# A table stage past five tiles, and three expert blocks set among the chains of the last two tiles

## The chip, the core and the metric

The kernel runs on one core of a Trainium2 chip. The core has five engines, each with an instruction queue that runs in order: PE (matrix multiplication and transposes into eight PSUM banks), DVE (vector work), ACT (activation functions and copies), POOL (vector work and indirect transfers, which gather or scatter rows by an index) and SP (here: plain transfers only). They wait for each other with semaphores that the code sets by hand. The metric is the time of one execution on the device, in microseconds, as the median of several runs.

## The reference

A Perceiver layer on 32 sequences of 32 tokens, width 256: cross attention on 257 context rows with 16 heads, differential self attention with 8 pairs of heads, and a mixture of 8 experts of which each token uses 2.

```python
x = x + xattn(layernorm(x), ctx, ctx, mask, ...)   # 16 heads, softmax over 257 keys
x = x + attn(layernorm(x), ...)                    # softmax_0 - diff_weight * softmax_1, rms over all heads
x = x + ffn(layernorm(x), ...)                     # below

# attn, at its end
rms = rsqrt(mean(o * o, axis=(-2, -1)) + eps)
return ((o * rms * norm_w) @ Wo.T + bo) * (1.0 - diff_weight)

# ffn
probs = softmax(xf @ router_w.T)
topv, topi = top_k(probs, 2)
probs = probs * mask_of(topi);  probs = probs / (probs.sum(-1) + 1e-09)
h = silu(einsum('nd,edf->nef', xf, gate_w) + gate_b) * (einsum('nd,edf->nef', xf, up_w) + up_b)
y = einsum('ne,ned->nd', probs, einsum('nef,efd->ned', h, down_w) + down_b)
```

Only the two chosen experts of a token need to be computed.

## The kernel before

The 1024 tokens are 8 tiles of 128 (T = 8); a tile is 4 batches of 32 (B = 32 in all). A loop over tiles is a pipeline of three stages: in pass t, `cross` does the cross attention of tile t batch by batch (j = 0 to 3), `attend` does the output projection and the self attention of tile t - 1, and `close` finishes tile t - 2: the second projection, its rms, the third layer norm (xn2), the router's logits, the choice of two experts, a slot number for each choice, and the scatter of (token, gate) entries to `slots` in memory. y0, the sum of x2 and the gated down biases, goes to `out`. Passes 0 and 1 are written out, passes 2 to 7 are a loop on each engine. Then, outside the loop, the last two tiles are finished: the functions are called with T (attend tile 7, close tile 6) and T + 1 (close tile 7).

The experts run over 23 blocks of 128 slots that belong to one expert each. For one block: SP loads 128 entries of `slots` (`load_ids`) and the expert's biases (`load_bias`); POOL gathers the 128 rows of xn2 from memory (`gather`); PE transposes them (`block_rows`), ACT copies them (xgT); PE multiplies by the gate and up weights (`block_gate`, `block_up`), DVE adds biases (`block_gate`, `block_up`) and multiplies by silu from ACT (`block_hidden`); PE transposes (`block_turn`), ACT copies, PE multiplies by the down weights (`block_down`), DVE weighs by the gate (`block_weigh`), and POOL adds the rows to `out` (`add`). All weights of the 8 experts are resident in `arena`; the last expert's lie where the context was and are loaded at the end.

Which expert a block has and where its slots start stands in `table`, made on DVE by `make_table` from the counts of choices. It is made in stages: when some tiles are counted, as many blocks as must be full by then are laid out. Before, stage 0 follows 6 tiles and gives 5 blocks, stage 1 follows 7 tiles and gives 2, the last gives the other 16. A stage needs the matmul `count_choices` on PE; a block of it needs the scatters of those tiles to have landed (`slots_stored`, `last_slots_stored`) before SP may load its ids.

Nothing reorders the instructions: the order on each engine is the order of the calls. Behind the loop it is a list written by hand for each engine, in which calls for tiles T and T + 1 alternate with calls for blocks 0 to 5; from block 5 or 6 on a loop in the generating code repeats one pattern. An instruction that waits holds everything behind it on its engine. PE reads a block's weight address with `block_weights`, a load into a register.

## Time and profile before

| | before |
|---|---|
| median of 3 runs | 518.05 us (517.75 to 520.04) |
| profiled execution | 515.0 us |
| its span | 513.3 us |
| PE busy | 463.7 us, 90% of the span |
| DVE busy | 292.3 us, 57% |
| ACT busy | 202.6 us, 39% |
| POOL busy | 189.0 us, 37% |

The profile is one execution. In it a busy share is a mean over the whole span, so it must be read by stretches. The table of tenths on the page cuts the span in 40 slices of 12.8 us; the windows do the same for stretches of one's own choice. In the timeline a row stands for one or some instructions of a line, with their start, the time that they take and, in brackets, how long the engine sat idle before them and what released it. In names of tiles numbers are left out; `work` is one buffer that holds most of the blocks' rows, `qT` holds the biases of a block at the end.

### The profile page before, as it was taken

How to read it: one execution, taken by the hardware profiler on the slowest of the kernel's cores; microseconds unless marked ns; L12 is line 12 of the kernel's file. 1: busy time of each engine (PE TensorE's matmuls, PEld its weight loads, DVE VectorE, ACT ScalarE, POOL GpSimd, SP SyncE). 2: the span in 40 equal slices, each digit the busy share in tenths (PEclk: the TensorE clock that was granted, in tenths of full speed). 3: DMA queues.
4: the chain of work that ended last, by engine and by line, in shares of the span. 5: the costliest groups of instructions: out<-in, count | busy, mean ns of one | idle time of the engine just before them, and what ended most of it. 6: DMA issues, size and time to landing. Idle time of an engine off the chain costs nothing.

```text
span 513.3 us, 11452 instructions
## 1 busy us (share of the span) xinstructions
PE 463.7 (90%) x3580; PEld 316.5 (62%) x3580; DVE 292.3 (57%) x1020; ACT 202.6 (39%) x567; POOL 189.0 (37%) x299
## 2 busy tenths in 40 slices
PE   7899999999999999999999993687967999999992
PEld 7467676776776775776776772354534555556651
DVE  5354445667667668668568568566673344344440
ACT  0255555555454554554554551143131222222220
POOL 5121143154154253253353343333341543343422
PEclk9799999999999999999999996589997999999997
DMA  8503604015405115115110121222434545555531
GB/s 266 186 23 103 230 22 161 26 34 122 73 31 160 35 32 163 30 45 153 27 51 10 41 66 37 93 65 70 82 72 102 134 126 124 125 131 126 123 73 20
DMA packets 37229, 46.10 MB, mean 90 GB/s; under 512 B 7896, under 2 KB 29408, under 8 KB 37200
## 3 DMA queue, kind: packets, MB, share of 16 engines
q1 hardware_dynamic: 31936, 39.55, 25.7%
q0 software_dynamic: 4928, 6.05, 7.8%
q8 instruction: 15, 0.25, 0.2%
q10 hardware_dynamic: 336, 0.14, 0.1%
q14 instruction: 14, 0.11, 0.1%
HBM read 39.78 MB, written 6.03 MB: 89 GB/s over the span
## 4 chain that ended last, share of the span: by engine, by line
PE 71%; DVE 9%; issue 8%; POOL 6%; DMA 2%; ACT 1%; POOLq 1%; DVEq 0%
PE bank L712 10%; PE bank L863 9%; PE bank L726 9%; PE bank L891 6%; PE bank L872 6%; PE bank L793 6%; PE bank L808 4%; PE bank L974 3%; PE bank L826 2%; PE bank L882 2%; DVE attT_bd L1463 2%; PE bank L769 2%; PE bank L964 2%; PE bank L914 2%; PE bank L992 2%
## 5 line engine op out<-in xcount | busy, mean ns | idle before, releaser
L1349 DVE CUSTOM_DVE_ANT_0 work<-bank,mask_add 128x257 f32<-128x257 f32 x128 | 49.7, 424 | 63.8 <-PE bank L793 63.4
L1209 ACT ACTIVATE work<-work,s_min 128x257 f32<-128x257 f32 x128 | 64.2, 504 | 37.9 <-DVE s_min L1349 37.9
L712 PE MATMUL bank<-arena,wk 128*128 128x256 f32 x256 | 64.1, 393 | 0.3 <-DMA arena<-in_ctxT 0.3
L565 POOL DMA_INDIRECT out<-work,ids x23 | 36.5, 1587 | 65.5 <-DVE work L1449 62.0
L726 PE MATMUL bank<-wv,arena 128*128 128x256 f32 x256 | 60.5, 379 | 0.0
L712 PEld LDWEIGHTS bank<-arena,wk 128*128 128x128 f32 x256 | 46.2, 190 | 10.6 <-issue 3.8
L726 PEld LDWEIGHTS bank<-wv,arena 128*128 128x128 f32 x256 | 48.6, 190 | 6.6
L863 PE MATMUL bank<-arena,work 128*128 x92 | 48.3, 650 | 2.1 <-issue 0.2
L1424 DVE TENSOR_TENSOR work<-bank,qT 128x512 f32<-128x512 f32 x23 | 15.9, 691 | 52.9 <-PE bank L863 52.9
L891 PE MATMUL bank<-arena,work 128*128 x184 | 43.6, 380 | 0.8 <-ACT work L1147 0.8
L891 PEld LDWEIGHTS bank<-arena,work 128*128 128x128 f32 x184 | 34.9, 190 | 15.1 <-issue 11.5
L544 POOL TENSOR_TENSOR spread<-same_query,p_inv 128x128 f32<-128x128 f32 x32 | 12.8, 400 | 85.0 <-DVE p_inv L1358 84.9
L872 PE MATMUL bank<-arena,work 128*128 x92 | 43.4, 594 | 0.0
L808 PE MATMUL bank<-ident,work 128*128 128x128 f32 x256 | 39.5, 278 | 0.0
L607 POOL TENSOR_TENSOR q_bd<-qk,head_mask 128x1024 f32<-128x1024 f32 x15 | 28.4, 1912 | 21.9 <-ACT qk L1176 21.9
L808 PEld LDWEIGHTS bank<-ident,work 128*128 128x128 f32 x256 | 30.0, 143 | 9.9 <-issue 7.5
L1142 ACT ACTIVATE work<-work 128x512 f32<-128x512 f32 x23 | 14.5, 630 | 50.0 <-DVE work L1424 50.0
L555 POOL DMA_INDIRECT work<-expert_x,ids x23 | 23.1, 1003 | 29.2 <-DMA ids<-slots 22.4
L1135 ACT COPY work<-bank 128x256 f32<-128x256 f32 x23 | 8.6, 373 | 60.1 <-PE bank L847 60.1
L593 POOL DMA_INDIRECT slots<-entry,slot_u x16 | 16.8, 1052 | 35.2 <-DVE chosen_sum L1534 32.2
L872 PEld LDWEIGHTS bank<-arena,work 128*128 128x128 f32 x92 | 17.2, 190 | 20.1 <-issue 20.1
L863 PEld LDWEIGHTS bank<-arena,work 128*128 128x128 f32 x92 | 17.0, 206 | 19.4 <-issue 19.3
(219 smaller groups left out, 821.3 us busy)
## 6 DMA issues: line engine op xcount, KB each, us to landing
qT<-expert_bias SPq DMA_DIRECT2D x23, 512.0 KB, 3.7
arena<-in_ctxT SPq DMA_DIRECT2D x32, 256.0 KB, 2.8
...
```

Source lines behind the costliest of these rows:

```text
L555: g.indirect_dma_start(out=xg[n % 2], out_offset=None, in_=expert_x, in_offset=bass.IndirectOffsetOnAxis(ap=ids_i[:, n, 0:1], axis=0)).the ...
L565: g.indirect_dma_start(out=out, out_offset=bass.IndirectOffsetOnAxis(ap=ids_i[:, n, 0:1], axis=0), in_=y_rows[n % 2], in_offset=None, comp ...
L607: ins = g.tensor_tensor(q1_bd[:, c, :, :, :], q4[:, c, :, :].unsqueeze(2).to_broadcast([P, BT, HH, S]), head_mask[:, :].unsqueeze(1).unsqu ...
L712: ins = mm(bank[0][:, oc * KM:(oc + 1) * KM], wk[:, c, oc * P:(oc + 1) * P], ctx_b[j][:, c, :], start=(c == 0), stop=(c == DC - 1))
L726: ins = mm(bank[1][:, kt * D:(kt + 1) * D], ctx_b[j][:, c, kt * P:(kt + 1) * P], wv[:, c, :], start=(c == 0), stop=(c == DC - 1))
L793: ins = mm(bank[2 + g % 2][at_s:at_s + 64, 0:K], q_bd[j][at_q:at_q + 32, c, :, :].rearrange("p h q -> p (h q)"), kT[i][at_q:at_q + 32, c, ...
L808: ins = nc.tensor.transpose(bank[4 + c][:, kt * 2 * P + g * P:kt * 2 * P + (g + 1) * P], p_exp[j % 2][:, 2 * c + g, kt * P:(kt + 1) * P], ...
L863: ins = mm(bank[0][:, :], xgT[:, c, :], arena[:, bass.ds(w + c * F, F)], start=(c == 0), stop=(c == DC - 1))
L872: ins = mm(bank[1][:, :], xgT[:, c, :], arena[:, bass.ds(w + (DC + c) * F, F)], start=(c == 0), stop=(c == DC - 1))
L891: ins = mm(bank[4][:, 0:D], hT[:, f, :], arena[:, bass.ds(w + 2 * DC * F + f * D, D)], start=(f == 0), stop=(f == FT - 1))
L1209: a.activation(p_exp[i][:, g, :], s_m[g][:, :], ACT.Exp, bias=s_min[:, g:g + 1], scale=-1.0, accum_out=p_sum[i][:, g:g + 1]).then_inc(exp_ ...
L1349: w.tensor_tensor_reduce(out=s_m[g][:, :], in0=bank[2 + g % 2][:, 0:K], in1=mask_add[:, :], scale=1.0, scalar=BIG, op0=ALU.add, op1=ALU.mi ...
```

## The change

The tables get one stage more: 3 blocks when 5 tiles are counted, 2 more at 6, 2 more at 7, 16 at the end. The loop's last pass is written out as well, and in it PE counts the five tiles (`count_choices` in batch 0), DVE makes the first table (`count_blocks` in batch 1, `stage_table(0)` at the end of it), SP loads the first ids, POOL gathers blocks 0 and 1, and PE and ACT turn the rows of block 0 (`block_rows(0)` in batch 3). Slots and y0 of tile 5 leave the last pass and come right behind it. Behind the loop the calls for blocks 0 to 2 follow the last scores, and the calls for the last two tiles are set between them on every engine.

For that the blocks' buffers move: gathered rows go to two buffers of the mask, xgT to `zeros`, and g, h, u, silu, y and hT to parts of `work` that are free earlier, with new waits on the exponentials and on `spread_ready` for block 0. ACT holds the copy of a block's rows until the up matmuls of the block before are done (`up_ps`). Queries and keys of tile 7 are two halves in two banks (`attend_half`). ACT takes over the last batch's second copy (`pT[1]`). The three parts of the last expert get semaphores of their own.

Three smaller edits act in every pass: the factor 1 - diff_weight is folded into `so` once, so that `close_rms` is one operation; `norm_stats` of x1 stands ahead of x1b; `o1_sq` is squared from the copy and not from the bank, and `close_project` waits for the two separately. Among the steady blocks `block_weights(n + 1)` stands ahead of `block_rows(n + 1)`.

PE behind the scores of the last batch, before: the count, both turns of the last batch (banks 4 and 5), its weighing, the spread and the projections of tiles 6 and 7 stand ahead of block 0's rows.

```order
L793 MATMUL bank3<-kT_odd,q_bd3 64x257 x2
L826 MATMUL bank6<-work,v_rows0 32x64 x16
L947 MATMUL bank1<-bd_r,gatesT 128x256
L71 REGISTER_ALU
L71 COMPARE_AND_BRANCH
L839 MATMUL bank0<-chosen_sum,ones_sq 128x8
L808 MATMUL bank4<-ident,work 128x128 x4
L808 MATMUL bank5<-ident,work 128x128 x4
L826 MATMUL bank6<-work,v_rows1 32x64 x16
L956 MATMUL bank7<-spread,head_dims 64x256 x4
L905 MATMUL bank2<-attT_bd,v1 32x128 x8
```

The same place now, from the rank of the last pass (L959 to L961): L866 is block 0's rows, L882 its gate, L967 the seed of tile 5.

```order
L961 MATMUL bank1<-ident,gates 8x128
L866 MATMUL bank0<-ident,masked 128x128 x2
L826 MATMUL bank5<-ident,work 128x128 x4
L811 MATMUL bank2<-kT_odd,q_bd3 64x257 x2
L811 MATMUL bank3<-kT_odd,q_bd3 64x257 x2
L844 MATMUL bank6<-work,v_rows0 32x64 x16
L826 MATMUL bank4<-ident,work 128x128 x4
L874 TENSOR_LOAD table
L874 ISA x2
L882 ISA
L882 MATMUL bank0<-arena,zeros 128x512
```

Block 0's rows are turned ahead of the last batch's second scores, and its gate stands between the two turns of the last batch; the count is no longer there.

POOL behind the loop, before, from the spread of the last batch (L546): att of tile 6, then the gather of block 0, rms and the two rstd, the gathers of blocks 1 and 2, the queries.

```order
L546 TENSOR_TENSOR spread<-same_query,work 128x4x32
L572 TENSOR_TENSOR s1<-s1,p1_fac 128x512
L575 TENSOR_TENSOR att<-s1 128x256
L555 DMA work<-expert_x,ids 128x256
L579 TENSOR_TENSOR rms<-ms,neg_half 128x1
L581 TENSOR_SCALAR rms<-rms,one_m_dw 128x1
L600 TENSOR_SCALAR rstd<-mv 128x1
L601 TENSOR_TENSOR rstd<-rstd,neg_half 128x1
L586 TENSOR_SCALAR rstd2<-mv2 128x1
L587 TENSOR_TENSOR rstd2<-rstd2,neg_half 128x1
L555 DMA work<-expert_x,ids 128x256 x2
L607 TENSOR_TENSOR q1_bd<-qk1,head_mask 128x1024
```

POOL now, from the same spread (L562): L607 is the scatter of tile 5's slots, L571 the gathers of blocks 3 and 4, L581 the addition of block 0's result.

```order
L562 TENSOR_TENSOR spread<-same_query,work 128x4x32
L588 TENSOR_TENSOR s1<-s1,p1_fac 128x512
L591 TENSOR_TENSOR att<-s1 128x256
L607 DMA slots<-entry,slot_u 10112x2 x2
L614 TENSOR_SCALAR rstd<-mv 128x1
L615 TENSOR_TENSOR rstd<-rstd,neg_half 128x1
L595 TENSOR_TENSOR rms<-ms,neg_half 128x1
L571 DMA mask_i<-expert_x,ids 128x256
L571 DMA masked<-expert_x,ids 128x256
L600 TENSOR_SCALAR rstd2<-mv2 128x1
L601 TENSOR_TENSOR rstd2<-rstd2,neg_half 128x1
L581 DMA out_0<-work,ids 1152x256
```

Blocks 0 to 2 are gathered ahead of these rows; a scatter and two gathers now stand ahead of tile 6's rstd2.

The diff, cut to its core:

```diff
 TA = T - 2
-NSTAGE = [-(-(TOPK * P * t - E * (P - 1)) // P) for t in (TA, TA + 1)] + [NB]
-assert NSTAGE == [5, 7, 23]
+NSTAGE = [-(-(TOPK * P * t - E * (P - 1)) // P) for t in (TA - 1, TA, TA + 1)] + [NB]
+assert NSTAGE == [3, 5, 7, 23]
...
-    with eng.Fori(2, T) as t:
+    with eng.Fori(2, T - 1) as t:
         steps.base, steps.n = (t - 2) * per_tile + before, 0
         body(t, True, True, True)
         assert steps.n == per_tile, (steps.sem, steps.n)
-    steps.base, steps.n = 0, before + (T - 2) * per_tile
+    steps.base, steps.n = 0, before + (T - 3) * per_tile
+    body(T - 1, True, True, True)
+def is_last(t):
+    return isinstance(t, int) and t == T - 1
...
             sp.wait_ge(bias_stored, 16 * BT)
-            sp.wait_ge(batch_ready, B + BT - 1)
-            sp.wait_ge(slots_stored, 16 * TOPK * TA)
+            sp.wait_ge(batch_ready, B)
+            sp.wait_ge(slots_stored, 16 * TOPK * (TA - 1))
             sp.wait_ge(table_ready, 1)
             load_ids(0)
             load_bias(0)
             load_ids(1)
             load_bias(1)
             load_ids(2)
-            store_xn2(TA, last_xn2_stored)
+            sp.wait_ge(v_ps, B)
+            load_expert(E - 1, 1, late_in[1])
+            sp.wait_ge(s_ps, 4 * (B - 1))
+            load_expert(E - 1, 2, late_in[2])
+            store_y0(TA - 1, y0_stored)
+            load_bias(2)
+            sp.wait_ge(slots_stored, 16 * TOPK * TA)
+            sp.wait_ge(table_ready, 2)
             load_ids(3)
-            load_bias(2)
             load_ids(4)
             load_bias(3)
+            store_xn2(TA, last_xn2_stored)
...
+            sp.wait_ge(last_slots_stored, 16 * TOPK)
+            sp.wait_ge(table_ready, 3)
+            load_ids(5)
+            load_ids(6)
+            load_bias(5)
             store_xn2(TA + 1, last_xn2_stored)
-            store_y0(TA, last_y0_stored)
-            sp.wait_ge(last_slots_stored, 16 * TOPK)
...
             def close_rms(t):
                 pool.wait_ge(ms_ready, t - 1)
-                step(g.tensor_tensor(rms[:, :], ms[:, :], neg_half[:, 0:1], ALU.pow))
-                settle(pool)
-                g.tensor_scalar(rms[:, :], rms[:, :], one_m_dw[:, 0:1], None, ALU.mult).then_inc(rms_ready, 1)
+                g.tensor_tensor(rms[:, :], ms[:, :], neg_half[:, 0:1], ALU.pow).then_inc(rms_ready, 1)
             def close_rstd(t):
...
+                if is_last(t):
+                    pool.wait_ge(pads_in, 32 * (1 + T - TA))
+                    pool.wait_ge(xn2_stored, 16 * (TA - 1))
+                    gather(0)
+                    gather(1)
...
+            gather(2)
             spread_batch(T - 1, BT - 1)
             close_att(T)
-            pool.wait_ge(pads_in, 32 * (1 + T - TA))
+            close_slots(T - 1, slots_stored)
+            attend_rstd(T)
+            close_rms(T)
             pool.wait_ge(xn2_stored, 16 * TA)
-            gather(0)
-            close_rms(T)
-            attend_rstd(T)
+            gather(3)
+            gather(4)
             close_rstd(T)
...
+            pool.wait_ge(y0_stored, 16 * (TA - 1))
+            add(0)
             attend_queries(T, 1)
-            gather(3)
+            add(1)
             close_att(T + 1)
-            add(0)
             close_slots(T, last_slots_stored)
-            gather(4)
             close_rms(T + 1)
+            add(2)
             close_rstd(T + 1)
-            add(1)
-            add(2)
-            close_slots(T + 1, last_slots_stored)
             pool.wait_ge(last_xn2_stored, 16)
             gather(5)
+            gather(6)
+            pool.wait_ge(y0_stored, 16 * TA)
...
+            def attend_half(to, w, done):
+                pe.wait_ge(x1T_evac, T)
+                for oc in range(DC):
+                    for c in range(DC):
+                        ins = mm(to[:, oc * P:(oc + 1) * P], w[:, c, oc * P:(oc + 1) * P], xn1T[:, c, :],
+                                 start=(c == 0), stop=(c == DC - 1))
+                ins.then_inc(done, 1)
...
+                    if j == 3 and is_last(t):
+                        pe.wait_ge(k_evac, B)
+                        block_rows(0)
...
+                    if j == 0 and is_last(t):
+                        pe.wait_ge(slots_ready, TA - 1)
+                        pe.wait_ge(o_evac, t * BT - 1)
+                        count_choices()
...
-            pe.wait_ge(slots_ready, TA)
-            pe.wait_ge(k_evac, B)
-            count_choices(bank[0])
             turn(T - 1, BT - 1, 0)
+            pe.wait_ge(table_ready, 1)
+            w = block_weights(0)
+            pe.wait_ge(experts_in, 48 * (E - LATE))
+            pe.wait_ge(late_in[0], 16)
+            block_gate(0, w)
+            close_seed(T - 1)
             turn(T - 1, BT - 1, 1)
+            pe.wait_ge(late_in[1], 16)
+            pe.wait_ge(y0_ready, TA)
+            block_up(0, w)
             weigh(T - 1, BT - 1)
             attend_spread(T)
+            pe.wait_ge(pT1_evac, B)
+            block_rows(1)
+            w_last, w = w, block_weights(1)
+            block_turn(0)
+            block_gate(1, w)
+            pe.wait_ge(slots_ready, TA)
+            pe.wait_ge(o_evac, B)
+            count_choices()
+            block_rows(2)
+            attend_project(T)
             close_weigh(T)
+            block_up(1, w)
...
+            pe.wait_ge(late_in[2], 16)
+            block_down(0, w_last)
+            w_last, w = w, block_weights(2)
+            block_gate(2, w)
             turn_rows(misc, xn1, xn1_ready, T, x1T_ps)
+            block_up(2, w)
+            attend_half(misc, sq, qk1_ps)
+            block_turn(1)
+            pe.wait_ge(count_taken, 2)
+            attend_half(bank[6], sk, k1_ps)
             turn_rows(place(T), xn2, xn2_ready, T - 1, x2T_ps)
-            pe.wait_ge(experts_in, 48 * (E - LATE))
-            pe.wait_ge(late_in, 48 * LATE)
-            block_gate(0, w)
+            attend_v(T)
+            block_rows(3)
             close_route(T)
-            attend_qk(T)
-            block_up(0, w)
-            attend_v(T)
-            block_rows(1)
-            block_turn(0)
+            block_down(1, w_last)
             attend_scores(T)
+            w_last, w = w, block_weights(3)
+            block_rows(4)
+            block_gate(3, w)
+            block_turn(2)
+            block_up(3, w)
             close_rank(T)
...
             w_last, w = w, block_weights(4)
             block_gate(4, w)
+            pe.wait_ge(slots_ready, T - 1)
+            count_choices()
+            block_up(4, w)
+            close_weigh(T + 1)
+            close_project(T + 1)
+            block_turn(3)
+            block_down(3, w_last)
+            turn_rows(place(T + 1), xn2, xn2_ready, T, x2T_ps)
+            block_rows(5)
+            close_route(T + 1)
+            block_turn(4)
+            block_down(4, w)
+            w = block_weights(5)
...
-            block_up(4, w)
-            block_down(3, w_last)
+            block_gate(5, w)
+            pe.wait_ge(slots_ready, T)
+            count_choices()
+            block_up(5, w)
...
+            block_turn(5)
+            for n in range(6, NB):
                 block_gate(n, w)
                 block_up(n, w)
                 block_down(n - 1, w_last)
                 if n + 1 < NB:
+                    w_last, w = w, block_weights(n + 1)
                     block_rows(n + 1)
...
                 act.wait_ge(xgT_ps, n + 1)
-                a.copy(xgT, bank[5][:, 0:D].rearrange("p (c k) -> p c k", c=DC)).then_inc(xgT_evac, 1)
+                if n == 0:
+                    act.wait_ge(pads_in, 32 * (1 + T - TA))
+                else:
+                    act.wait_ge(up_ps, n)
+                a.copy(xgT, (bank[5] if n else bank[0])[:, 0:D].rearrange("p (c k) -> p c k", c=DC)
+                       ).then_inc(xgT_evac, 1)
...
             turn0(B)
-            close_o1(T, bank[2])
-            block_rows(0)
-            attend_x1T(T)
-            close_x2T(T, bank[2])
+            act.wait_ge(pT_ps, 2 * B)
+            a.copy(pT[1][:, :, :], bank[5][:, :].rearrange("p (k n) -> p k n", k=KT)).then_inc(pT1_evac, 1)
+            attend_exp(T - 1)
             block_silu(0)
-            attend_qk(T)
-            close_lg_exp(T)
-            attend_v(T)
             block_rows(1)
             block_turned(0)
...
-            def stage_table(s):
-                first, after = (0, *NSTAGE)[s:s + 2]
+            def read_count(s):
                 whole = s < len(NSTAGE) - 1
                 dve.wait_ge(count_ps, s + 1)
-                step(w.tensor_scalar(count_i[:, :], bank[6 if s else 0][:, 0:E], float(0 if whole else P - 1), None, ALU.add))
+                w.tensor_scalar(count_i[:, :], bank[6][:, D:D + E], float(0 if whole else P - 1), None, ALU.add
+                                ).then_inc(count_taken, 1)
+            def count_blocks(s):
+                dve.wait_ge(count_taken, s + 1)
                 step(w.tensor_scalar(nblocks_i[:, :], count_i[:, :], P.bit_length() - 1, None, ALU.logical_shift_right))
                 step(w.tensor_copy(nblocks[:, :], nblocks_i[:, :]))
                 step(w.tensor_tensor(nblocks[:, :], nblocks[:, :], done[:, :], ALU.subtract))
+            def stage_table(s):
+                first, after = (0, *NSTAGE)[s:s + 2]
                 make_table(first, after)
-                if whole:
+                if s < len(NSTAGE) - 1:
...
+                    if j == 1 and is_last(t):
+                        stage_table(0)
...
-            stage_table(0)
             invert_sums(B, 1)
+            close_y0(T - 1, bank[1])
             close_sums(T)
-            turn1(B)
+            block_gate(0)
+            close_slots(T - 1)
+            block_up(0)
+            pick_heads(B, BT - 1)
+            block_hidden(0)
+            weigh_tail(T)
             close_turn(T)
-            pick_heads(B, BT - 1)
-            dve.wait_ge(o_evac, B)
             finish_weighing(T)
+            read_count(1)
+            count_blocks(1)
+            block_gate(1)
+            stage_table(1)
+            attend_x1(T, x1b_last)
+            block_up(1)
             close_ms(T, bank[2])
-            attend_x1(T, x1b_last)
+            attend_xn1(T)
+            block_hidden(1)
+            block_weigh(0)
             close_x2(T, bank[2], x1b)
-            attend_xn1(T)
+            block_gate(2)
             close_xn2(T)
```

## Rows read from the trace of the kernel before

**Rows 1.** The page's second part: busy tenths and granted clock, 40 slices of 12.8 us.

```profile
PE   7899999999999999999999993687967999999992
...
PEclk9799999999999999999999996589997999999997
```

**Rows 2.** Windows of that span: stretch, its length, busy time (instructions) per engine, clock, DMA, GB/s.

```profile
313.00:336.00 23.00, 12.32 (x77) 7.67 (x78) 12.35 (x47) 3.73 (x8) 8.71 (x14) 0.50 0.20 64
336.00:384.00 48.00, 39.27 (x183) 24.10 (x181) 34.04 (x125) 15.28 (x28) 17.54 (x18) 0.96 0.32 68
384.00:391.00 7.00, 3.11 (x9) 1.99 (x10) 2.06 (x10) 0.96 (x2) 2.53 (x2) 0.51 0.69 121
```

**Rows 3.** Timeline of PE from the loop's end: start us, us, engine, line, operation, count [idle].

```profile
308.90 0.69 PE L947 MATMUL bank<-bd_r,gatesT 8*128 8x256 f32 x2
...
319.37 0.65 PE L826 MATMUL bank<-work,v_rows 128*32 128x64 f32 x16 [4.84 <-DVE work L1568]
...
334.20 2.97 PE L863 MATMUL bank<-arena,work 128*128 x4
...
369.02 0.51 PE L929 MATMUL bank<-wr,xn2T 128*128 128x8 f32 x4
...
374.12 1.98 PE L863 MATMUL bank<-arena,work 128*128 x4 [0.23 <-issue]
...
387.89 0.69 PE L847 MATMUL bank<-ident,work 128*128 128x128 f32 x2 [5.70 <-DMA work<-expert_x,ids]
...
396.23 1.98 PE L863 MATMUL bank<-arena,work 128*128 x4
```

**Rows 4.** Timeline of PE, the gate of the block behind.

```profile
402.42 1.98 PE L863 MATMUL bank<-arena,work 128*128 x4
```

**Rows 5.** Timeline of POOL in the last pass and behind the loop.

```profile
289.86 0.31 POOL L581 TENSOR_SCALAR rms<-rms,one_m_dw 128x1 f32<-128x1 f32 x1 [0.17 <-POOL rms L579]
...
312.44 1.04 POOL L593 DMA_INDIRECT slots<-entry,slot_u  x1 [0.30 <-issue]
...
323.62 1.20 POOL L555 DMA_INDIRECT work<-expert_x,ids  x1 [3.06 <-DMA ids<-slots]
...
340.12 1.91 POOL L607 TENSOR_TENSOR q_bd<-qk,head_mask 128x1024 f32<-128x1024 f32 x1 [4.43 <-ACT qk L1176]
...
381.36 0.97 POOL L593 DMA_INDIRECT slots<-entry,slot_u  x1 [0.30 <-issue]
382.63 0.98 POOL L555 DMA_INDIRECT work<-expert_x,ids  x1 [0.30 <-issue]
```

**Rows 6.** Timeline of POOL, the gather of block 7.

```profile
398.70 0.99 POOL L555 DMA_INDIRECT work<-expert_x,ids  x1 [0.31 <-issue]
```

**Rows 7.** Timeline of the SP queue: loads of the slot entries (ids).

```profile
319.31 0.36 SPq L408 DMA_DIRECT2D ids<-slots  x1
...
388.39 0.33 SPq L408 DMA_DIRECT2D ids<-slots  x1
```

**Rows 8.** Timeline of DVE in the last pass.

```profile
294.85 0.40 DVE L1481 TENSOR_SCALAR xn<-x,mv,rstd 128x256 f32<-128x256 f32 x1
...
295.34 0.43 DVE L1349 CUSTOM_DVE_ANT_0 work<-bank,mask_add 128x257 f32<-128x257 f32 x1
```

**Rows 9.** Timeline of DVE behind the loop.

```profile
313.07 0.15 DVE L1406 TENSOR_SCALAR count_i<-bank 128x8 int32<-128x8 f32 x1
...
316.51 0.16 DVE L1398 TENSOR_SCALAR table<-b_first 128x5 int32<-128x5 f32 x1
...
320.59 1.79 DVE L1463 STREAM_TRANSPOSE attT_bd<-att 32x256 f32<-32x256 f32 x4 [1.36 <-POOL att L575]
...
340.15 2.96 DVE L1649 TENSOR_TENSOR q_bd<-qk,head_mask 128x1024 f32<-128x1024 f32 x1
...
373.10 0.16 DVE L1486 COPY lg<-bank 128x8 f32<-128x8 f32 x1
```

**Rows 10.** The page's fifth part: the blocks' gate additions on DVE.

```profile
L1424 DVE TENSOR_TENSOR work<-bank,qT 128x512 f32<-128x512 f32 x23 | 15.9, 691 | 52.9 <-PE bank L863 52.9
```

236 lines of the change are left out of this document (120 added, 116 removed).

## The prediction

> **What bounds the kernel now.** I read the page's second part first [rows 1]. PE is at nine tenths or more in slices 3 to 24 and again from slice 32, and between them lies a trough of some 90 us in which the granted clock falls too. The windows then size it [rows 2]: from 313 to 336 us PE is busy 12.32 of 23 us at half clock, from 336 to 384 it is busy 39.27 of 48, from 384 to 391 it is busy 3.11 of 7 at half clock. That is 23.3 us of idle, and the 15.4 us of work at the lower level (1.2 GHz) would take 7.7 us less at 2.4: 31 us lie open, and nothing that reorders work can win more. The timeline of PE names the waits in it [rows 3]. The loop's last matmul starts at 308.90. PE then waits 4.84 us for the last batch's second copy, since DVE counts and builds the first table first, from 313.07 to 316.51 and four small steps more [rows 9]. Block 0's gate starts at 334.20. At 387.89 block 5's rows come after 5.70 us of waiting. From block 6 on a block takes 6.19 us (396.23 to 402.42 [rows 3, 4]) without a gap, so everything behind is fixed by when block 7's gate starts, **402.42 us**.
>
> Behind that wait stands a chain through the last tile: scores, softmax, second projection, route, slots, scatter to memory, ids back, gather. The scatter is the dear link: ids of block 0 are fetched 6.87 us after the second scatter starts (312.44 to 319.31), those of block 7 7.03 after (381.36 to 388.39) [rows 5, 7]. From ids to the gather's start it is 4.31 (319.31 to 323.62). From gather to rows it is 5.26 where the scatters stand ahead in the queue (382.63 to 387.89); from gather to the block's gate it is 3.72 where PE did not wait (398.70 to 402.42) [rows 3 to 7].
>
> **The change, part by part.** Passes 2 to 6 of the loop keep their work but for one POOL operation: the scaling of rms (0.31 us and 0.17 ahead of it [rows 5]) is folded into the weights once. PE does not wait there, so I count nothing; at most it would be that 0.5 us in each of five passes, either way.
>
> *The last pass.* The table (count of five tiles, three blocks) now stands on DVE behind xn2 and ahead of the third batch's masks, which before followed at once (294.85, 295.34 [rows 8]). The table proper takes 3.4 us (313.07 to 316.51 with its count, then four steps of 0.2; the three counting steps move elsewhere and hide in an idle stretch). rms and the later x1b give back 0.8, so the masks come 2.6 us later. Between zero and all of that reaches PE; ACT's exponentials, and behind them its copies of x2T and qk, stand after the masks, so I take 1.5. Rows of block 0 and the count cost PE 0.35 each, the seed (0.69 with its load, half that in the stream) leaves. Rows 0 should be there: table at 297.1, ids 0.8 later, gather when POOL has finished the queries at 304.3, rows at about 308.4, when PE asks. Loop end: **+1.9**, 310.8. Range 0 to 3.5. If the rows are late, the last batch's turn and scores stand behind them on PE, and each us costs one.
>
> *From the loop's end to tile 7's turned attention.* PE now has blocks to do, so DVE sets the pace. Two masks, the softmax's three passes and a pick bring it to 314.3 (310.8 and 3.5). Then it holds, in order, up to the second transposition of att: eleven 512-wide passes of blocks 0 to 3 at 0.69 [rows 10], 7.6; two transpositions of 1.79 [rows 9], 3.6; the table for tile 6 with its count, 20 steps of 0.2, 4.1; one softmax and two sums, 4.3; some 17 passes over 256 columns at 0.4 to 0.45 (xn2 takes 0.40 [rows 8]), 7.3; choices, slots and gates in steps of 0.1 to 0.2, 5.2; half of the queries, 1.6. Sum 33.7. That half took 2.96 beside POOL's 1.91 (340.15 and 340.12 [rows 9, 5]), so 1.05 alone; now POOL is a little ahead of it, and I take 1.6 between.
>
> The Trainium skill (SBUF — State Buffer, "Who interferes with whom") says that a DVE operation with two SBUF inputs and a GpSimd operation that reads SBUF exclude each other for a whole instruction; the trace agrees, since 2.96 is 1.91 and 1.05. If the two start together again, the sum by that rule is 1.4 us longer, 508.4 in place of 507.0.
>
> To the 33.7 come waits: 0.6 for exp of tile 6 (now behind both copies on ACT), 1.4 for rstd2 (POOL has gathers 3 and 4 ahead of it), 1.6 for silu of block 2. So attT is ready at **351.7**. The waits may vanish or double: 3.6 either way.
>
> Other new waits I count at nothing: ACT holds the copy of a block's rows until the up matmuls of the block before have read theirs (behind it stand the copies of x1T and of turned rows, all due later), and the up matmuls of block 0 wait 0.9 for y0 of tile 5, inside DVE's time. SP fetches ids 0 to 2 ahead of the last expert's up and down weights, which leave about 1.5 us later and are due only at 315 and 327.
>
> *To block 5's rows.* Slots of tile 6 are ready 2.2 us before that, the second scatter starts at 351.7, ids 7.0 later, gather 3.9 later (between 4.31 and the 3.06 that POOL waited of it [rows 5]), rows 3.7 later (between 2.8, which is 3.72 less the 0.9 from rows to gate, and 5.26): **366.3**. PE has nothing else in that stretch, since route of tile 7, turn 4 and the rest stand behind rows 5: it will idle some 5 us and fall to the lower clock, as it did at 384. This is where the gain goes.
>
> *To tile 7's scatter.* Before, route started at 369.02 and the second scatter at 381.36: 12.3, of which 3.6 passed before DVE came to the logits (373.10 [rows 3, 5, 9]), because a table stood in front. Now it waits for them: 8.7, and 0.7 for the rows at the lower clock. Scatter at **375.7**.
>
> *To block 7's gate.* 7.0 to ids (382.7), 3.9 to the gather (386.6), 4.8 to the gate (between 3.72 and 5.26 with 0.9 and a slow clock behind): **391.4**. Blocks 5 and 6 are done by PE in this time, with one more wait behind the last table.
>
> *The blocks behind.* The same matmuls; the register load of the weights' address moves from behind block_turn to ahead of block_rows. It should hide under block_down. Where short work stood before it, it showed 0.23 (374.12 [rows 3]); if it shows in all 15 blocks, that is 3.5 us.
>
> Sum: 402.42 to 391.4, **11.0 us earlier**. The profiled run took 515.0 us (span 513.3, and 1.7 around it), which gives 504.0; the median of the runs is 518.05, which gives **507.0**.
>
> **Rivals.** *PE stays fed.* If DVE loses its waits and the scatter answers at once, the chain is 7.5 us quicker: no waits on DVE (3.6), rows and gate at their shortest (2.8 and 3.72 in place of 3.7 and 4.8: 2.0), nothing lost in the loop (1.9). The gate starts at 384 and the time is 499.6; the floor, with PE never idle, is 371. For it: 31 us lie open. Against it: two round trips through memory follow each other and nothing in the order fills them.
>
> *POOL's order holds the chain.* Gathers 0 and 1 stand ahead of batch 30's spread, gathers 3 and 4 ahead of rstd2. Each waits for ids that SP fetches only after a scatter. If ids take the 7 us of the scatter in place of 3.9, both places wait 3 us, and the chain moves by 6: 513. For it: POOL waited 3.06 for ids in its first gather [rows 5]. If block 0's rows come late, PE stands in the loop itself and the change does not do what it says; that has this price too.
>
> *Slower: the clock.* Waits now recur every 3 to 5 us from 310 to 390. Before, PE was at 1.2 GHz from 313 to 336 [rows 2] though it had work. From 308.90 to 402.42 PE has some 62 us of work at full clock (93.5 less the 31 that lie open); in my walk it has 81 us for it, so 19 us of idle time hide as much slow work. It decides from 30 us of work at the lower level (19 and the 11 won); with 40, the time is 528. Against it: from 336 to 384 the granted clock was 0.96 with 8.7 us of gaps, and the work between gaps is now longer.
>
> **How the numbers follow.** The likeliest case, 507.0, has 0.59, and by its own terms 501 to 512. PE fed has 0.20, POOL's order 0.17, the clock 0.04. What a measurement can tell from no change is about 0.5%, 2.6 us: below 515.5 is faster. The first two cases lie below it but for a sliver, so do four fifths of the third (0.14): faster 0.91, same 0.04, slower 0.05 with the clock's 0.04 and the third's last hundredth. The range, 500 to 513, leaves about one in ten on each side.
>
> **What would show it.** Right: the loop's last matmul 1 to 3 us later; block 0's gate near 311.5 us; first table on DVE near 294 to 298; DVE busy over 85% from 314 to 352; PE idle about 5 us ahead of block 5's rows, waiting for a gather; ids of blocks 5 and 7 about 7 us behind their second scatters; a block period of 6.19. Wrong: PE waiting at rows 0 inside the loop for over 1.5 us; ids back much quicker or slower than 7 us; a clock at 0.5 for more than 12 us of the stretch; a period of 6.4.

## The result and the profile after

| | before | after |
|---|---|---|
| median of the runs shown with the result | 517.94 us (517.75 to 520.04, 4 runs) | 504.38 us (503.46 to 505.94, 4 runs) |
| profiled execution, its span | 515.0, 513.3 | 504.1, 502.3 |

The ratio of the times, after to before, is 0.9753, with a 95% interval of 0.9718 to 0.9788: 13.6 us faster by the medians, 10.9 by the two profiled executions, and 507.0 was forecast. The page of the kernel after answers to [rows 1]: PE's trough begins a slice later and has no slice under seven tenths (one of three tenths and two of six before), and three slices of it in place of four have a lower granted clock.

```profile
PE   7899999999899899999999999798777999999991
...
PEclk9799999999999999999999999999768999999997
```

The windows of the same kernel (columns as in [rows 2]) cut the stretch at its kinds of work. Up to 360 us PE works at full clock with some 7 us of gaps; from 360 to 375 it is idle for a quarter of the time and granted 0.61 of its clock.

```profile
313.00:336.00 23.00, 20.22 (x120) 11.32 (x121) 19.67 (x69) 6.90 (x14) 7.57 (x11) 1.00 0.17 53
336.00:360.00 24.00, 20.16 (x119) 12.90 (x117) 19.06 (x72) 8.54 (x17) 10.87 (x11) 0.98 0.26 60
360.00:375.00 15.00, 11.16 (x38) 8.69 (x39) 7.18 (x26) 5.41 (x9) 6.24 (x6) 0.61 0.48 115
375.00:392.00 17.00, 13.55 (x42) 7.30 (x41) 9.65 (x39) 3.13 (x6) 5.58 (x5) 0.87 0.24 60
```

PE's timeline of the kernel after, to be held against [rows 3, 4]. Here and below turn(3), gate(5) or hidden(5) is the call for that block, and ids 7, gather 7 or rows 7 are those of block 7. The rows of block 0 are turned in the loop without a wait (309.99). At 312.05 starts the first turn of the last batch, PE's first matmul behind the last pass; it is called the loop's last turn below. Block 0's gate starts at 312.97 (334.20 before). Then come the waits in small pieces, 2.18 before turn(3), 0.76 before down(3) and 2.06 before block 5's rows, and at 383.63 one of 3.34. Block 7's gate starts at 391.53 (402.42 before), and the next 6.19 later. From block 7's gate to the end of the span it is 110.77 us (110.88 before), so the change works ahead of it.

```profile
309.99 0.38 PE L866 MATMUL bank<-ident,masked 128*128 128x128 f32 x2
...
312.05 0.66 PE L826 MATMUL bank<-ident,work 128*128 128x128 f32 x4
312.97 1.98 PE L882 MATMUL bank<-arena,zeros 128*128 x4 [0.27 <-issue]
...
360.25 1.12 PE L901 MATMUL bank<-ident,work 128*128 128x128 f32 x4 [2.18 <-DVE work L1526]
362.13 3.78 PE L910 MATMUL bank<-arena,work 128*128 x8 [0.76 <-ACT work L1199]
365.70 0.48 PE L942 MATMUL bank<-ident,xn 128*128 128x128 f32 x2
368.24 0.44 PE L866 MATMUL bank<-ident,mask_i 128*128 128x128 f32 x2 [2.06 <-DMA mask_i<-expert_x,ids]
...
383.63 1.12 PE L901 MATMUL bank<-ident,work 128*128 128x128 f32 x4 [3.34 <-DVE work L1526]
384.54 2.79 PE L882 MATMUL bank<-arena,zeros 128*128 x4
...
390.61 0.38 PE L866 MATMUL bank<-ident,mask_i 128*128 128x128 f32 x2
...
391.53 1.98 PE L882 MATMUL bank<-arena,zeros 128*128 x4
```

DVE in the same execution holds the waits of the walk: for the exponential of tile 6 (1.31), for rstd2 (1.47) and for silu of block 2 (1.95; the row names no releaser, but ACT's silu, the row ahead of it, ends at 340.22). At 352.75 it turns tile 7's attention. Behind the last table stand block 5's second bias (381.96) and its product, for which PE's turn at 383.63 waited.

```profile
317.35 0.69 DVE L1538 TENSOR_REDUCE p_sum<-s 128x16 f32<-128x512 f32 x1 [1.31 <-ACT s L1244]
...
337.34 0.41 DVE L1566 TENSOR_SCALAR xn<-x,mv,rstd 128x256 f32<-128x256 f32 x1 [1.47 <-POOL rstd L601]
...
339.58 0.64 ACT L1194 ACTIVATE work<-work 128x512 f32<-128x512 f32 x1
340.30 1.52 DVE L1526 TENSOR_TENSOR work<-work 128x512 f32<-128x512 f32 x1 [1.95 <-issue]
341.75 1.21 DVE L1750 TENSOR_TENSOR q_bd<-qk,head_mask 128x1024 f32<-128x1024 f32 x1
...
352.75 1.77 DVE L1548 STREAM_TRANSPOSE attT_bd<-att 32x256 f32<-32x256 f32 x4
...
381.88 0.17 DVE L1471 TENSOR_SCALAR table<-b_first 128x16 int32<-128x16 f32 x1
...
382.89 0.68 DVE L1526 TENSOR_TENSOR work<-work 128x512 f32<-128x512 f32 x1
```

POOL of that kernel answers to [rows 5, 6]: second scatter of tile 6, gather 5, second scatter of tile 7, gather 7.

```profile
354.62 0.99 POOL L607 DMA_INDIRECT slots<-entry,slot_u  x1 [0.30 <-issue]
...
363.26 1.14 POOL L571 DMA_INDIRECT mask_i<-expert_x,ids  x1 [0.27 <-issue]
...
378.66 0.98 POOL L607 DMA_INDIRECT slots<-entry,slot_u  x1 [0.30 <-issue]
386.21 0.99 POOL L571 DMA_INDIRECT mask_i<-expert_x,ids  x1 [6.57 <-issue]
```

And SP's queue answers to [rows 7], with the ids of blocks 5 and 6 and of block 7.

```profile
360.44 1.44 SPq L420 DMA_DIRECT2D ids<-slots  x2
...
383.63 0.33 SPq L420 DMA_DIRECT2D ids<-slots  x1
```

**Where the two measures of the gain differ.** The loop's last pass starts later after than before. The power for rms in it starts at 290.48, and at 289.12 before, which is 1.36 later.

```profile
290.48 0.57 POOL L595 TENSOR_TENSOR rms<-ms,neg_half 128x1 f32<-128x1 f32 x1 [4.53 <-DVE ms L1553]
```

In the eleven kernels of the experiments that are built on the one after, the same instruction starts between 287.80 and 290.39, and pass 2's is 1.63 us later already (101.83 and 100.20), so the late start is a difference between executions. (The last pass, now written out, takes 37.53 us up to that power in place of 37.77, which is why 1.63 has become 1.36.) From it to block 7's gate the change takes 113.30 us down to 101.05: 12.25 us. For the experiments I use a distance that no start touches, below called the distance: from the loop's last turn on PE to block 7's gate, **79.48 us** in the kernel after (391.53 less 312.05).

### The profile page after: what moved, and what is told of

The parts are those of the page before. It is cut to its first block, busy times and chain, and to the rows that moved or that the text cites. A ratio compares the mean times of both kernels' runs of the same rounds, so it can differ in the third digit from the quotient of the medians.

```text
span 502.3 us, 11370 instructions
## 1 busy us (share of the span) xinstructions
PE 462.2 (92%) x3582; PEld 315.1 (63%) x3582; DVE 294.4 (59%) x1041; ACT 203.7 (41%) x569; POOL 185.5 (37%) x288
## 4 chain that ended last, share of the span: by engine, by line
PE 70%; DVE 12%; issue 8%; POOL 4%; DMA 3%; ACT 1%; POOLq 1%; SPq 0%; DVEq 0%
PE bank L730 10%; PE bank L744 9%; PE bank L882 8%; PE bank L910 7%; PE bank L891 7%; PE bank L811 6%; PE bank L826 4%; PE bank L994 2%; PE bank L844 2%; PE bank L787 2%; DVE attT_bd L1548 2%; PE bank L901 2%; PE bank L984 1%; PE bank L933 1%; PE bank L1022 1%
## 5 line engine op out<-in xcount | busy, mean ns | idle before, releaser
L581 POOL DMA_INDIRECT out<-work,ids x23 | 36.8, 1598 | 51.5 <-DVE work L1534 45.6
L910 PE MATMUL bank<-arena,work 128*128 x184 | 47.5, 404 | 2.3 <-ACT work L1199 2.3
L882 PE MATMUL bank<-arena,zeros 128*128 x92 | 46.6, 630 | 2.0 <-issue 0.3
L910 PEld LDWEIGHTS bank<-arena,work 128*128 128x128 f32 x184 | 36.7, 202 | 15.7 <-issue 11.4
L560 POOL TENSOR_TENSOR spread<-same_query,p_inv 128x128 f32<-128x128 f32 x32 | 12.8, 399 | 85.0 <-DVE p_inv L1425 84.8
L891 PE MATMUL bank<-arena,zeros 128*128 x92 | 43.6, 596 | 0.1
L891 PEld LDWEIGHTS bank<-arena,zeros 128*128 128x128 f32 x92 | 17.0, 190 | 19.7 <-issue 19.7
L811 PE MATMUL bank<-arena,q_bd 32*64 32x257 f32 x256 | 24.5, 400 | 5.2 <-ACT arena L1253 2.8
L607 POOL DMA_INDIRECT slots<-entry,slot_u x16 | 16.7, 1046 | 32.0 <-DVE chosen_sum L1619 29.3
L882 PEld LDWEIGHTS bank<-arena,zeros 128*128 128x128 f32 x92 | 16.5, 199 | 18.2 <-issue 18.2
L1259 ACT COPY v_rows<-bank 128x512 f32<-128x512 f32 x32 | 18.7, 585 | 21.1 <-PE bank L744 21.0
```

Of the source, the lines that this page charges most:

```text
L581: g.indirect_dma_start(out=out, out_offset=bass.IndirectOffsetOnAxis(ap=ids_i[:, n, 0:1], axis=0), in_=y_rows[n % 2], in_offset=None, comp ...
L811: ins = mm(bank[2 + g % 2][at_s:at_s + 64, 0:K], q_bd[j][at_q:at_q + 32, c, :, :].rearrange("p h q -> p (h q)"), kT[i][at_q:at_q + 32, c, ...
L882: ins = mm(bank[0][:, :], xgT[:, c, :], arena[:, bass.ds(w + c * F, F)], start=(c == 0), stop=(c == DC - 1))
L891: ins = mm(bank[1][:, :], xgT[:, c, :], arena[:, bass.ds(w + (DC + c) * F, F)], start=(c == 0), stop=(c == DC - 1))
L910: ins = mm(bank[4][:, 0:D], hT[:, f, :], arena[:, bass.ds(w + 2 * DC * F + f * D, D)], start=(f == 0), stop=(f == FT - 1))
L1259: a.copy(v[i][:, :, :], bank[1][:, :].rearrange("p (k d) -> p k d", k=KT)).then_inc(v_evac, 1)
```

## Experiments

The ratios are to the kernel before, run on the same chip as the experiment. Its medians were 516.19, 515.69, 515.88 and 518.80 in the four sets, so times of different sets are compared by ratio, and by the distance. A distance comes from one trace each, and such traces compare to about 1.5 us (last section): a smaller difference counts only where the rows behind it show where it comes from.

### The edits inside the loop alone

```diff
-step(pow(rms));  rms = rms * one_m_dw        # POOL, each pass
+pow(rms)                                     # and so = so * norm_w * one_m_dw, once
-x1b; norm_stats(x1)
+norm_stats(x1); x1b                          # and o1_sq from o1T
```

> The kernel before with the edits inside the loop alone: the scaling of rms folded into the weights, the statistics of x1 ahead of x1b, the squares from the evacuated copy. My theory (PE sets the pass, these edits lie beside it): the pass stays at 37.77 us and the time at that of the kernel before, within 0.5 us. Rival: the operation on POOL lies on a chain that ends a pass; then each of six passes is about 0.5 us shorter and the time about 3 us less.

Measured: 516.17 us against 516.19, ratio 0.9998 (0.9982 to 1.0013). The power for rms starts at 137.67, 175.44, 213.21, 250.98: a pass of 37.77 as before. The forecast of nothing holds, and the gain lies behind pass 6.

### The first stage behind the loop

```diff
 # last pass: count_choices, count_blocks, stage_table(0),
-#   gather(0), gather(1) and block_rows(0) stand in it
+#   all stand behind it, the gathers behind close_att(T) on POOL
```

> The changed kernel with the first count, table and gathers moved behind the loop, and all else as changed. Chain theory (the chain through tile 7 on DVE sets block 7's gate): the loop ends 1.8 us earlier, block 0's gate comes 7 to 8 us later than 312.97, DVE spends 4 us more ahead of tile 7's softmax, and block 7's gate comes 2 us later (1 to 4.5): about 506.5 us. Rival, PE-bound: the blocks start 6 us later, and so does everything behind: about 510. Rival, the stage in the last pass is the whole gain: about 515.

Measured: 516.73 us, ratio 1.0012 (0.9995 to 1.0029). All of the gain is gone, as the last rival had it; both of my estimates were too low. PE's timeline of this run shows why: block 0's rows, asked for at 315.4, come at 325.92.

```profile
325.92 0.66 PE L865 MATMUL bank<-ident,masked 128*128 128x128 f32 x2 [10.49 <-DMA masked<-expert_x,ids]
```

And its DVE, which has block 0's first bias ahead of tile 5's slots and of all of tile 7's chain, stands still for 12.16 us.

```profile
330.79 0.69 DVE L1503 TENSOR_TENSOR work<-bank,qT 128x512 f32<-128x512 f32 x1 [12.16 <-PE bank L881]
```

From the power for rms (289.36) to block 7's gate (403.69) it is 114.33 us, 13.28 more than after. I had counted a round trip of 7 us and let DVE work in it. Without block 0's rows at the loop's end, the order by hand that weaves block 0 in front of the chains gains nothing. The edits are not two gains that add. What the stage in the last pass is worth without the new order was not run.

### Two microseconds between tile 7's slots and their scatter

```diff
+for _ in range(3):                           # POOL, ahead of the scatter
+    step(rstd = rstd2 ** -0.5)
 close_slots(T + 1, last_slots_stored)
```

> The changed kernel with three dependent powers on one column (about 0.75 us each, 2.2 us in all) on POOL between tile 7's slots and their scatter. Chain theory: scatter, ids, gather 7 and block 7's gate all come later by 1.5 to 2.2 us, 79.5 us from the loop's last turn to that gate become 81 to 81.7; about 506.3 us. Rival, PE's own work or hidden(5) behind the last table sets that gate: 0 to 0.3 us.

Measured: 504.42 us, ratio 0.9773 (0.9750 to 0.9796), so the times can't tell it from the kernel after. By the trace the second scatter is 2.54 us later (69.15 behind the last turn, 66.61 after), ids 7 2.32, gather 7 2.23, and block 7's gate 1.22: the distance is 80.70. Neither theory has that. Gather 7 had a slack of about 1 us, and the next experiment says from what.

Its SP queue tells something else. The table was done at 380.0, SP waited 3.6 us more for the scatter, and the ids went out at 384.32, 4.75 behind the start of the second scatter (379.57): here that is the scatter's time alone.

```profile
384.32 0.33 SPq L420 DMA_DIRECT2D ids<-slots  x1
```

### gate(6) in the wait for hidden(5)

```diff
 block_rows(6)
+block_gate(6, w)
 block_turn(5)
```

> The changed kernel with PE's gate(6) ahead of turn(5), in the 3.3 us that PE waits there for hidden(5). Theory A (PE's own path, turn(5) behind the last table and then gate, up and down at the lower clock, sets block 7's gate): 0.5 to 1.5 us earlier, then rows 7 are what PE waits for. Theory B (the scatter of tile 7, ids and gather 7 set it): no change, within 0.3 us, and PE waits about as long ahead of rows 7 as it won.

Measured: 503.37 us with a wide interval (ratio 0.9786, 0.9737 to 0.9834), so the times decide nothing; the distance is 78.81, 0.67 less. Now PE waits ahead of rows 7:

```profile
387.43 0.44 PE L866 MATMUL bank<-ident,mask_i 128*128 128x128 f32 x2 [2.07 <-DMA mask_i<-expert_x,ids]
...
388.41 1.98 PE L882 MATMUL bank<-arena,zeros 128*128 x4
```

POOL of the same run issued the gather 3.23 us earlier:

```profile
384.20 0.99 POOL L571 DMA_INDIRECT mask_i<-expert_x,ids  x1 [5.93 <-issue]
```

So in the kernel after the rows of block 7 were there at about 386.21 + 3.23 = 389.44, and PE asked for them at 390.61: theory A by 1.17 us, then B. Here the distance shrank by less than 1.17 since gather 7 came 0.44 later (74.60 behind the last turn, 74.16 after). It fits the run before too: 2.23 later less 1.17 is 1.06, and 1.22 was measured.

### Tile 7's tail first

```diff
 block_turn(3)                                # PE
-block_down(3); turn_rows(xn2); block_rows(5)
-close_route(T + 1); block_turn(4); block_down(4)
-close_rank(T + 1); block_gate(5)
+turn_rows(xn2); close_route(T + 1); block_down(3)
+block_turn(4); block_rows(5); close_rank(T + 1)
+block_gate(5); count_choices(); block_down(4)
 # ACT: lg_exp ahead of turned(4), rows(5); DVE: weigh(3) behind gates,
 # weigh(4) behind the last table; POOL: close_slots(T + 1) ahead of add(4)
```

> The changed kernel with tile 7's tail first on every engine: xn2's turn and route ahead of down(3) and of block 5's rows, rank ahead of down(4), the weighings of blocks 3 and 4 behind gates and table, the scatter ahead of add(4). Chain theory: xn2 is turned at 363.5 in place of 365.7, the router's logits reach DVE at 365 in place of 369.1, the second scatter starts at 373 to 374 in place of 378.7, and block 7's gate comes 4.5 us earlier (3 to 5.5): about 499.9 us. Rival, PE-bound (PE's work up to block 7 is what fills the time): no gain, or up to 2 us slower since down(3) and down(4) wait longer.

Measured: 499.69 us, ratio 0.9663 (0.9642 to 0.9684), distance 75.81, 3.67 less. PE of this run turns xn2 at 362.95, which is 51.37 behind its last turn (53.65 after), and finds rows 7 there when it asks:

```profile
311.58 0.66 PE L826 MATMUL bank<-ident,work 128*128 128x128 f32 x4
...
362.95 0.69 PE L942 MATMUL bank<-ident,xn 128*128 128x128 f32 x2 [2.14 <-DVE xn L1566]
...
386.47 0.38 PE L866 MATMUL bank<-ident,mask_i 128*128 128x128 f32 x2
...
387.39 1.98 PE L882 MATMUL bank<-arena,zeros 128*128 x4
```

Same work, another order on four engines, 3.67 us, and an interval that does not meet that of the kernel after: PE was not the bound, and tile 7's tail was behind work that could wait.

### The exponential of tile 6 ahead of a copy

```diff
-pT1 copy; attend_exp(T - 1)                  # ACT, behind the loop
+attend_exp(T - 1); pT1 copy
```

> The changed kernel with one move on ACT behind the loop: the exponential of tile 6's scores ahead of the copy of the last batch's second half, so that DVE does not wait 1.31 us for it. Theory (DVE's order from the loop's end to tile 7's turned attention sets the end): everything behind comes 1.0 to 1.3 us earlier, block 7's gate 78.2 to 78.5 us behind the loop's last turn in place of 79.5, the time about 503.2. Rival (ids and gathers of blocks 3 and 4, or PE, set it): below 0.4 us.

Measured: 501.56 us, ratio 0.9725 (0.9696 to 0.9755), distance 77.72, 1.76 less. This interval overlaps that of the kernel after, so the times show no gain; the trace does. DVE's sums start 3.91 us behind the last turn in place of 5.30: that is the wait. Tile 7's attention is turned 39.56 behind it in place of 40.70. The rest lies within what the clock moves (gate(5) 1.88 in place of 2.53, gate(6) 3.62 in place of 2.79). So in this trace what is late in DVE's list is late at the end; that the two are equal is not shown.

### rstd of tile 6 ahead of gathers 3 and 4

```diff
-gather(3); gather(4); close_rstd(T)          # POOL
+close_rstd(T); gather(3); gather(4)
```

> The changed kernel with rstd of tile 6 ahead of gathers 3 and 4 on POOL. My theory (POOL's order is not on the chain that ends): rstd2 comes 1.1 us earlier, rows 3 about 1 us later, and block 7's gate moves by minus 0.3 to plus 0.8 us: about 504.5 us. Rival of the prediction, POOL's order holds the chain: 1 us or more earlier, below 503.5.

Measured: 505.99 us, ratio 0.9805 (0.9775 to 0.9834), distance 83.42: 3.9 us longer, against both, though the ratio's interval still touches that of the kernel after. About 1.1 of it comes from PE's clock ahead of the edit (gate(1) takes 3.03 in place of 1.88; the runs with gate(6) first and with queries first have that too). The rest I put down to POOL: gather 3 no longer starts before x2's statistics but behind them, at 25.36 us behind the last turn in place of 21.96, and the queries behind it.

```profile
335.12 1.16 POOL L571 DMA_INDIRECT mask_i<-expert_x,ids  x1 [0.27 <-issue]
...
338.92 2.50 POOL L621 TENSOR_TENSOR q_bd<-qk,head_mask 128x1024 f32<-128x1024 f32 x1
```

DVE's hidden(2) then starts 0.2 us behind the queries and ends 0.56 behind them, a pass of 0.68 in 2.85:

```profile
339.13 2.85 DVE L1526 TENSOR_TENSOR work<-work 128x512 f32<-128x512 f32 x1 [3.23 <-ACT work L1194]
```

So turning POOL's order round for gathers 3 and 4 does not help; in this trace it costs.

### Tile 7's queries first

```diff
 # PE: scores ahead of down(1); ACT: exp of tile 7 ahead of lg_exp
-hidden(2); q_bd half; lg, top; weigh(1); softmax; gates; gate(3); sums   # DVE
+q_bd half; hidden(2); softmax; lg, top; sums; weigh(1); gates; gate(3)
-add(0); attend_queries(T, 1)                 # POOL
+attend_queries(T, 1); add(0)
```

> The changed kernel with tile 7's queries first: POOL's half ahead of add(0), DVE's half ahead of hidden(2), the scores ahead of down(1), softmax ahead of tile 6's choices, its exponential ahead of tile 6's. DVE theory: scores start 2.5 us earlier (343.2 to 340.7), the attention is turned 2.5 us earlier, and block 7's gate comes 1.5 to 3 us earlier: about 502.2 us. Rival (tile 6's slots and third table, which now stand behind tile 7's softmax, set block 5 and with it the end): 0, or up to 1 us slower.

Measured: 505.61 us, ratio 0.9796 (0.9756 to 0.9837), distance 83.51. The scores do start 1.4 us earlier (29.75 behind the last turn, 31.16 after). But weigh(1) had moved behind the sums on DVE, add(1) waits for it on POOL, and close_att of tile 7 stands behind add(1):

```profile
347.36 1.57 POOL L581 DMA_INDIRECT out<-work,ids  x1 [6.67 <-DVE work L1534]
```

An edit on two engines was undone by the queue of a third, which I had not followed. It says nothing on the theory that it was to test.

### Combinations

Exponential, tail and gate(6) first, with tile 7's rank right behind down(3):

> The changed kernel with tile 7's tail first, the exponential of tile 6's scores first, gate(6) ahead of turn(5), and rank of tile 7 right behind down(3). If the gains lie one behind the other on one chain, they add: 1.3 for the exponential, 3.7 for the tail, 0.8 for the rank and 0.5 to 1.2 for gate(6), block 7's gate 73 us behind the loop's last turn (72.3 to 74.5) in place of 79.5, a ratio to the kernel before of 0.961 (0.958 to 0.964). Rival, PE is the bound by now: no more than the tail alone, 75.8 us and 0.966.

Measured: 499.44 us, ratio 0.9678 (0.9653 to 0.9704), distance 75.95: the rival. But PE is not the reason. The second scatter starts 60.24 us behind the last turn (61.90 with the tail alone), and the ids only 7.70 later: the last table, behind block 5's gate on PE and its bias on DVE, is late, since that gate now takes 3.78 us at 1.2 GHz.

The same with queries first and close_att of tile 7 ahead of add(1):

> The one before with tile 7's queries and softmax first too, and close_att of tile 7 ahead of add(1) on POOL, which it stood behind when queries went first alone. DVE theory: tile 7's turned attention comes 2 us earlier again, block 7's gate 71 us behind the loop's last turn (70 to 73), a ratio of 0.957 (0.954 to 0.962). Rival, tile 6's slots or PE set the end: as the one before, 0.961, or worse where queries meet POOL's half.

Measured: 499.27 us, ratio 0.9675 (0.9632 to 0.9717), distance 75.72: no gain. POOL has tile 7's attention 2.5 us earlier, but DVE turns it 2.15 later (41.28 us behind the last turn, 39.13 in the first combination), since y0 of tile 6 stands ahead on DVE and waits for a seed that stands on PE behind rank and down(2); rank waits for gates, which now follow the softmax.

```profile
352.89 0.42 DVE L1630 TENSOR_TENSOR y<-bank,x 128x256 f32<-128x256 f32 x1 [2.23 <-PE bank L967]
353.23 1.77 DVE L1550 STREAM_TRANSPOSE attT_bd<-att 32x256 f32<-32x256 f32 x4
```

So the order of the queries is given up.

The first combination with the last count and table ahead of block 5:

```diff
+count_choices()                              # PE
 block_gate(5)
-count_choices()
-gate(5); count, stage_table(3); weigh(4); up(5)       # DVE
+count, stage_table(3); gate(5); up(5); ...; weigh(4)
-add(4); gather(7)                            # POOL
+gather(7); add(4)
```

> The first combination (exponential, tail, rank and gate(6) first), with the last count ahead of gate(5) on PE, the last table ahead of block 5's bias on DVE, and add(4) behind gather 7 on POOL. Theory: in that combination gate(5) at the lower clock stood ahead of the last count, so ids 7 came 7.7 us behind the second scatter, held by the table; now they come 5 to 5.5 behind it, gather 7 is 2 to 2.5 us earlier, and PE, which has no gap left from block 5's gate on but 0.9 us, becomes the bound: block 7's gate 75 us behind the loop's last turn (74 to 75.5), a ratio of 0.965. Rival, the chain still sets it: 73.5 us, 0.962.

Measured: **497.24 us, ratio 0.9591 (0.9563 to 0.9620)**, distance 75.20. The ids come 5.07 behind the scatter, and from block 5's gate to block 7's PE has one gap, of 0.54 us: PE's own work sets the end now, as expected. The ratio is better than the distance says, and the runs don't tell why (the kernel before had the longest median of the four sets here). PE of this run, from block 5's gate on:

```profile
370.41 3.78 PE L882 MATMUL bank<-arena,zeros 128*128 x4
...
379.88 1.98 PE L882 MATMUL bank<-arena,zeros 128*128 x4 [0.54 <-ACT zeros L1186]
...
385.58 0.38 PE L866 MATMUL bank<-ident,mask_i 128*128 128x128 f32 x2
...
386.51 1.98 PE L882 MATMUL bank<-arena,zeros 128*128 x4
```

The same with thirteen dummy matmuls in three waits of PE (`mm(bank[2], ident, sv)`):

> The same with thirteen dummy matmuls (128x128 by 256 columns, to a bank that nobody reads) in the three waits of PE ahead of turn(3), tile 7's turn of xn2 and its route. Theory (the lower clock behind these waits is what costs now): down(3) and block 5's gate take 1.9 us each in place of 3.8, rank and block 5 come 2 us earlier, and block 7's gate 72 to 74 us behind the loop's last turn, a ratio of 0.961. Rival (the clock does not follow, or tile 7's chain holds PE): no gain, up to 1.5 us slower since the dummies run at the lower clock.

Measured: **496.52 us, ratio 0.9583 (0.9551 to 0.9615)**, distance 74.77. The granted clock from 357 to 371 is 0.89 in place of 0.55, and down(3) takes 1.97. But rank then waits 1.71 us for tile 7's gates (its row names no releaser; DVE writes them from 366.62 to 366.85), and behind that block 5's gate is at the lower clock again:

```profile
363.27 1.97 PE L915 MATMUL bank<-arena,work 128*128 x8
366.96 0.36 PE L964 MATMUL bank<-chosen,before 128*128 128x8 f32 x2 [1.71 <-issue]
...
369.65 3.76 PE L887 MATMUL bank<-arena,zeros 128*128 x4
```

Between these two versions the intervals leave no difference; both are faster than the kernel after (0.9753, 0.9718 to 0.9788), and their intervals don't meet its own.

## Why the prediction was right

The forecast of block 7's gate, 391.4, stands beside 391.53. That they agree to 0.13 us is luck. Less the 1.36 us that the start lost, which are taken off the times of the walk below, the gate is at 390.17, and the steps are right by errors that cancel: four of them were some 4.9 us too short in sum, the two round trips from scatter to gather 5.6 too long, and DVE began its walk 0.5 ahead.

- **Edits in the loop: nothing.** Shown by the run with these edits alone.
- **The last pass, +1.9.** Right: 1.79 (312.05 less 308.90 and 1.36, the first matmul behind batch 30's weighing in either kernel; the weighing itself gives 1.78). The rows of block 0 were there, and PE did not wait for them.
- **DVE to tile 7's attention, 37.4 us.** 2.0 too short: 39.4 from 315.11, behind the last pick, to 354.52. The waits named were 0.6, 1.4 and 1.6; they were 1.31, 1.47 and 1.95, and 0.33 came for y0. That this list sets the pace agrees with the trace of the exponential, whose wait came off the end.
- **The shared port.** The half of the queries on DVE took 1.21, since hidden(2) was the one that met POOL (1.52 for 0.68, so 0.84 lost). The part of POOL's pass before that (it began at 338.82) fell into a wait for silu that was there anyway. The prediction's 1.05 for that half alone was 2.96 less 1.91, so 2.96 as the sum of the two shows nothing; by itself the half takes 1.21. The Trainium skill (SBUF — State Buffer, "Who interferes with whom") calls the shared port pair an exclusive lock and lets the order of issue decide who blocks. The 2.85 us above agree: POOL's pass had started 0.21 earlier, and DVE's ended 0.56 behind it.
- **Scatter to ids, 7.0.** The mis-sized term, twice. After it is 5.82 and 4.97. The 7.03 of [rows 5, 7] was the scatter's time in that execution: the last table was done at 386.30, and SP waited 1.3 us more for the scatter. After it waited 0.8 for it. With ids to gather (2.82 and 2.58 for 3.9) the two round trips were 5.6 us quicker than forecast in sum. The rows: DVE's last table before, and SP's waits before and after (engine, line, what it waited for: us in total, times, longest):

```profile
386.13 0.17 DVE L1398 TENSOR_SCALAR table<-b_first 128x16 int32<-128x16 f32 x1
...
SPq L407 <- DMA slots<-entry,slot_u: 1.3, 1, 1.3
...
SPq L419 <- DMA slots<-entry,slot_u: 0.8, 1, 0.8
```

  Why the same scatter is back sooner stays open. Before, the mean busy share of the DMA engines was 0.86 while it ran (381.36 to 387.66), and after 0.03 (378.66 to 382.90); but tile 5's scatter after, at a share of 0.21, took 8.52 to the ids (322.97 to 331.49), with 1.2 of SP's waiting for it behind the table. One latency from one place was too little to set the term by.

- **Block 5's rows, 366.3.** 366.88: later attention, faster ids, 4.98 for the gather in place of 3.7. PE idles for 5.0 us in front of it as forecast, but in three pieces, with down(3) at 1.2 GHz among them.
- **Tile 7's tail, 9.4.** 10.42 from block 5's rows to the second scatter, for down(4) at 1.2 GHz (3.78) stands ahead of rank. That this order costs 3.7 us, as the run with the tail first shows, was not in the walk, though it stands in the code.
- **Gather to gate, 4.8.** 5.32, but the rows were there after 3.23: in the last piece PE's own path, behind the last table on DVE, was later by 1.17 us. The walk had called it hidden.
- **From the profiled run to the median.** The sum was made from 515.0 and carried 3.05 us over to the median of 518.05. It gave 11.0 us; the change gives 12.25 by the trace and 13.6 by the medians. The kernel before had medians of 515.69 to 518.80 in the later sets, with the profiled 515.0 below all of them: a base of one execution against a median of three was worth as much as any term.

**The rivals.** *PE stays fed* did not come: the same PE work ends 3.7 us earlier in another order. *POOL's order* was to cost 3 us of waiting for ids in each of two places. It did not: POOL stood 0.17 ahead of gather 0 and 0.88 ahead of gather 3.

```profile
305.91 1.10 POOL L571 DMA_INDIRECT masked<-expert_x,ids  x1 [0.17 <-issue]
...
334.01 1.11 POOL L571 DMA_INDIRECT mask_i<-expert_x,ids  x1 [0.88 <-DMA ids<-slots]
```

That rival also had block 0's rows coming late, at the same 6 us; they were in time, and the second experiment, where they come late behind the loop, puts the price at 13.3. *The clock* took its share (0.61 from 360 to 375) without turning the sign.

**The signs.** Not all of them came. DVE is busy for 82% from 313 to 360 by the windows, and over 85% was named. The ids came clearly quicker than 7 us, which was named as a sign of being wrong. So was a clock at 0.5 for over 12 us: worked out from the windows from 336 to 392 at two levels, it is some 17 us, an estimate. The time stayed in the range all the same, since the quicker round trips made up for the terms that were too short.

## What to carry over

Before weaving independent blocks into a dependent chain on in-order queues, make sure that the first block's data are there when its first instruction is reached: one bias add that waited 12 us stopped the whole chain behind it here. Behind a chain that leaves by memory, put that chain's steps first on every engine, the count and table that its next load needs too, and let downs, weighings and adds wait; follow each moved instruction on all queues. A latency read once in a trace is one draw: from the second scatter to the ids this kernel shows 4.97, 5.82 and 8.52 in one execution. Put a range into the sum, and read from the waits what came last.

## What the runs showed beside

- A gather was back after 3.23 us where POOL had issued no other transfer in the 6.9 us before it (gather 7 in the run with gate(6) first), and after 4.55 where an add went out 2.1 us before (379.33, 381.41 and 385.96 in the first combination); 4.98 in the kernel after at block 5 (add at 360.40, gather at 363.26). That the add is the cause is not shown.
- The same place of the same instructions is at full clock in one execution and not in another: gate(1), behind a wait of 2.35 us, took 1.88 in the kernel after and 2.9 to 3.0 in three of the experiments, ahead of their edits; the granted clock there was 0.61 to 0.63 (320.5 to 324). In the run with dummies 8 us of the last pass, ahead of all of them, ran at 0.79 (296 to 304), which cost some 1.6 us. Single traces of this kernel compare to about 1.5 us.
